# Image 0's gate product made at the scan's end, and new orders in the last stage

## What was changed

Image 0's z (six products of 128 x 512) is made by TensorE after its last scan row and before the engines meet, in PSUM banks 0 to 4 and 7. For that one PSUM tensor of eight banks is shared by the scan and the last stage. TensorE waits there for the readers of those banks. ScalarE begins the last stage with the six SiLUs on them, and the z of image 0 leaves the ring. Mean 1 moves to a bank of the ring. The orders of calls on all four engines of the last stage are laid anew; the sums, taps and averages that they call stay the same ones. The calls up to the first convolutions are shown, and the end of VectorE's.

```diff
 LATE = 5
+EARLY = ((0, 1, 2), (3, 4, 7))
...
@@ -522,7 +521,9 @@
                     head(c)
                     settle(eng, flags_ready, c + 1)
                     eng.reg_load(live_stop, flags[0:1, 2:3])
+                    eng.reg_alu(done, done, 1, ALU.add)
             eng.nop()
+            return eng.snap(done)
 
         ones = seg_mask[:, 1:SEG * SW:SW][:, None, :].broadcast_to([P, CT, SEG])
 
@@ -772,11 +773,23 @@
                     spread_c(at + 2)
                 add_up(last_job - 1)
                 add_up(last_job)
-
+                pe.reg_alu(rests_added, rests_added, NDIR, ALU.add)
+
+            rests_added = pe.alloc_register("rests_added")
+            pe.reg_mov(rests_added, 1)
             project_x(0)
             project_dt(0)
             pe.wait_ge(setup, CT + SETUP)
-            rows(pe, head, rest)
+            total, rests = rows(pe, head, rest), pe.snap(rests_added)
+            pe.wait_ge(pre_copied, CT * total + CT)
+            pe.wait_ge(xd_copied, 2 * total + 2)
+            pe.wait_ge(weighed[0], CT * total)
+            pe.wait_ge(rest_added, rests)
+            for half in range(2):
+                for c in range(CT):
+                    for k in range(MT):
+                        pe.matmul(t.banks[:, EARLY[half][c], :], t.w_in0[:, k, DI + c * P:DI + (c + 1) * P],
+                                  t.xz[:, k, half * NX:(half + 1) * NX], start=(k == 0), stop=(k == MT - 1))
 
         @block.vector
         def _(dve):
...
+    RING = ("z100 z101 z102 z110 z111 z112 l000 l001 l020 l021 l010 l011 z200 z201 z202 z210 z211 z212 l100 l101 l120 "
+            "z300 z301 z302 l121 z310 z311 z312 l110 l111 l200 l201 l220 l221 l210 l211 p2200 p2201 p2210 p2211 l300 l301 "
+            "l320 l321 l310 l311 p2000 p2001 p2010 p2011 p3200 p3201 p3210 p3211 p3000 p3001 p3010 p3011 p3100 p3101 "
+            "p3110 p3111").split()
...
-        mean_ps, var_ps = psum("mean_ps", [P, NX]), psum("var_ps", [P, NX])
-        out_banks = psum("out_ps", [P, MT, NX])
+        mean_ps, var_ps, out_banks, ring = t.banks[:, 0, :], t.banks[:, 1, :], t.banks[:, 2:4, :], t.banks[:, 4:6, :]
         out_ps = out_banks[0:MP, :, :]
-        ring = psum("ring", [P, 2, NX])
-        conv_ps = psum("conv_ps", [P, 2, ROWS, WW])
+        conv_ps = t.banks[:, 6:8, :].rearrange("p a (h w) -> p a h w", w=WW)
         group_ps = conv_ps[0:MP, 0, 0, 0:MT]
...
@@ -1063,10 +1074,10 @@
         last_out = conv_ps[0:MP, :, :, :].rearrange("p a h w -> p a (h w)")
 
         def mean_place(n):
-            return conv_bank[n % 2] if at_end(n) else mean_ps[:, :]
+            return ring[:, 1, :] if n == 1 else conv_bank[n % 2] if at_end(n) else mean_ps
 
...
+                if j > 1:
+                    act.wait_ge(ring_ready, z_at(j - 1, 1, CT - 1) + 1)
                 for k in range(MT):
                     act.activation(xz[:, k, :], x[:, k, j, :], ACT.Identity, bias=t.gn_offset[:, k, j:j + 1],
                                    scale=t.gn_rstd[:, k, j:j + 1]).then_inc(xz_ready, 1)
@@ -1222,6 +1234,9 @@
 
             def silu_z(j, half, *tiles):
                 for c in tiles:
+                    if j == 0:
+                        act.activation(gate[:, half, c, :], t.banks[:, EARLY[half][c], :], ACT.Silu).then_inc(early_read, 1)
+                        continue
...
             load_tables(SILU)
+            silu_z(0, 0, 0, 1, 2)
+            silu_z(0, 1, 0, 1, 2)
             squares(0)
+            normalise_for_z(1)
             squares(1)
-            silu_z(0, 0, 0)
-            squares(2)
             load_tables(EXP_AND_LN)
             reciprocal_std(0)
+            scale_output_weights()
             reciprocal_std(1)
             load_tables(SILU)
-            silu_z(0, 0, 1, 2)
-            scale_output_weights()
+            silu_z(1, 0, 0, 1)
+            squares(2)
+            silu_z(1, 0, 2)
             squares(3)
-            silu_z(0, 1, 0, 1)
             load_tables(EXP_AND_LN)
             reciprocal_std(2)
-            load_tables(SILU)
-            silu_z(0, 1, 2)
-            normalise_for_z(1)
-            load_tables(EXP_AND_LN)
+            group_sums(0)
+            squares(4)
             reciprocal_std(3)
             load_tables(SILU)
-            silu_z(1, 0, 0, 1)
-            group_sums(0)
-            silu_z(1, 0, 2)
-            silu_z(1, 1, 0)
+            silu_z(1, 1, 0, 1)
+            squares(5)
             group_squares(0)
-            squares(4)
-            normalise_for_z(2)
+            silu_z(1, 1, 2)
             load_tables(EXP_AND_LN)
             group_rstds(0)
...
             load_tables(SILU)
             silu_z(2, 0, 0, 1)
             group_squares(1)
             silu_z(2, 0, 2)
-            silu_z(2, 1, 0)
+            exchange(0, 1)
+            silu_z(2, 1, 0, 1)
             load_tables(EXP_AND_LN)
...
@@ -1446,7 +1454,9 @@
                 else:
                     pe.wait_ge(sum_y_done, 2 * (n - 2) + 2)
                     pe.wait_ge(centred, CT * n)
-                    if n == 4:
+                    if n == 2:
+                        pe.wait_ge(early_read, 1)
+                    if n == 2:
                         pe.wait_ge(shift_ready, 1)
                     last = pe.matmul(mean_place(n), avg, sum_y[:, half, :], start=True, stop=True)
                 last.then_inc(mean_ready, 1)
@@ -1455,11 +1465,15 @@
                 if at_end(n):
                     if n == END:
                         pe.wait_ge(ring_read, len(RING))
+                    if n < 2:
+                        pe.wait_ge(early_read, n + 3)
                     for k in range(CT):
                         pe.wait_ge(squared, CT * n + k + 1)
                         last = pe.matmul(var_place(n), avg, end_square(n % 2, k), start=(k == 0), stop=(k == CT - 1))
                 else:
                     pe.wait_ge(sum_square_done, 2 * (n - 2) + 2)
+                    if n == 2:
+                        pe.wait_ge(early_read, 2)
                     after(pe, log_done, n if n > 2 else 0)
                     last = pe.matmul(var_place(n), avg, sum_square[:, :], start=True, stop=True)
                 last.then_inc(var_ready, 1)
@@ -1468,6 +1482,10 @@
                 after(pe, xz_ready, MT * j)
                 for c in tiles:
                     item = z_at(j, half, c)
+                    if item == 0:
+                        pe.wait_ge(early_read, 2 * CT - 1)
+                    elif item == 1:
+                        pe.wait_ge(centred, 2 * CT)
                     after(pe, ring_read, item - 1)
                     for k in range(MT):
                         last = pe.matmul(ring[:, item % 2, :], t.w_in0[:, k, DI + c * P:DI + (c + 1) * P], xz[:, k, cols(half)],
...
             def shift_of_beta():
 
-                pe.wait_ge(centred, 4 * CT)
+                pe.wait_ge(early_read, 1)
                 for m in range(MT):
...
             mean(0)
             mean(1)
+            shift_of_beta()
+            variance(0)
+            z(1, 0, 0, 1)
             mean(2)
-            z(0, 0, 0)
-            variance(0)
             variance(1)
+            project_gate(0, 0)
+            z(1, 0, 2)
             mean(3)
-            z(0, 0, 1, 2)
-            shift_of_beta()
-            z(0, 1, 0, 1)
+            project_gate(0, 1)
             variance(2)
-            z(0, 1, 2)
-            project_gate(0, 0)
+            mean(4)
+            z(1, 1, 0, 1)
             variance(3)
-            z(1, 0, 0, 1)
-            project_gate(0, 1)
-            z(1, 0, 2)
-            z(1, 1, 0)
-            mean(4)
+            mean(5)
             group_means(0)
-            z(1, 1, 1)
-            mean(5)
+            project_gate(1, 0)
             z(1, 1, 2)
             group_variances(0)
-            project_gate(1, 0)
             variance(4)
             mean(6)
+            project_gate(1, 1)
+            project_local(0, 0, 0)
+            variance(5)
+            project_local(0, 0, 1)
+            project_local(0, TEN, 0)
             mean(7)
-            project_local(0, 0, 0, 1)
-            variance(5)
-            project_gate(1, 1)
-            project_local(0, TEN, 0, 1)
...
-                    dve.wait_ge(ring_read, z_at(j, half, k) + 1)
+                    if j == 0:
+                        dve.wait_ge(early_read, CT * half + k + 1)
+                    else:
+                        dve.wait_ge(ring_read, z_at(j, half, k) + 1)
...
@@ -1840,110 +1860,107 @@
             mixing_kernels()
             centre(0)
             centre(1)
+            add_shift()
+            scale(0, 0)
+            apply_gate(0, 0)
+            scale(0, 1)
+            apply_gate(0, 1)
             centre(2)
+            residual_gate(0, 0)
             centre(3)
-            scale(0, 0)
-            scale(0, 1)
-            apply_gate(0, 0)
-            add_shift()
-            scale(1, 0)
-            apply_gate(0, 1)
-            residual_gate(0, 0)
-            scale(1, 1)
```

(173 more changed lines are left out.)

108 lines of the change are left out of this document (44 added, 64 removed).

## What the kernel has to compute

```python
# block 0, _gn(x) goes in
xz = x @ W_in
x_val, z = (xz[..., :D_INNER], xz[..., D_INNER:])            # 384 channels each
xv = silu(depthwise 3x3 convolution of x_val + conv_b)
y = y1 + y2 + y3 + y4                                        # selective scans of xv: rows, columns, each both ways
mu = jnp.mean(y, axis=-1, keepdims=True)
var = jnp.mean(jnp.square(y - mu), axis=-1, keepdims=True)
y = (y - mu) * jax.lax.rsqrt(var + 1e-05) * gamma + beta
y = y.reshape(B, H, W, D_INNER) * jax.nn.silu(z)
x = x + y @ W_out
# block 1, _gn(x) goes in
local = depthwise 3x3 convolution of (x @ W_in + b_in)
mixed = 0.25 * (lr + rl + tb + bt) + local                   # moving averages of local in four directions
normed = (mixed - mu) * jax.lax.rsqrt(var + LN_EPS) * ln_g + ln_b
x = x + normed @ W_out + b_out
```

## The kernel as it stood

| what | before |
|---|---|
| time, median of 3 (range) | 630.81 us (628.39 to 631.09) |
| profiled execution: its own time, span | 628.81 us, 626.9 us |
| mean granted TensorE clock | 0.866 |
| busy: TensorE, VectorE, ScalarE, GpSimd | 525.8, 518.3, 341.1, 156.9 us |
| share of the span: TensorE, VectorE | 84%, 83% |

### One profiled run, no edit

The page is one execution under the profiler, slowest core; times in us unless marked ns, Lnnn a source line. Parts: engine busy times, 40 slices in busy tenths (PEclk is TensorE's granted clock), DMA queues, the critical chain, the costliest instruction groups (busy, mean ns, idle before and its releaser), DMA issues.

```text
span 626.9 us, 5075 instructions
## 1 busy us (share of the span) xinstructions
PE 525.8 (84%) x1464; PEld 262.0 (42%) x1464; DVE 518.3 (83%) x524; ACT 341.1 (54%) x512; POOL 156.9 (25%) x126
## 2 busy tenths in 40 slices
PE   6999999347479977437998899899999789778996
PEld 5444444223247743313443343344444444555542
DVE  2999999759796759997565799999899999999443
ACT  3446534366956706584869665833571843632440
POOL 6000000202486712025615320000620033215210
PEclk8999999766575556568998899999999999997999
DMA  9200000000000000008000000000000000010103
GB/s 243 70 1 0 1 1 0 0 0 1 1 1 0 0 5 0 1 0 202 0 1 1 0 0 1 1 0 0 2 1 0 2 0 0 1 50 1 50 9 93
DMA packets 3749, 11.52 MB, mean 18 GB/s; under 512 B 412, under 2 KB 808, under 8 KB 3720
## 3 DMA queue, kind: packets, MB, share of 16 engines
q1 hardware_dynamic: 2960, 9.87, 5.9%
q10 hardware_dynamic: 760, 1.30, 0.8%
HBM read 8.02 MB, written 3.15 MB: 18 GB/s over the span
## 4 chain that ended last, share of the span: by engine, by line
PE 25%; DVE 22%; issue 4%; ACT 3%; DVEq 0%; ACTq 0%
DVE y L1747 11%; PE t_out_ps L1482 8%; PE t_ring L1473 5%; PE t_conv_ps L1542 2%; PE t_ring L1531 2%; DVE t_ema_h L1753 2%; DVE t_ema_w L1753 2%; PE t_conv_ps L1445 2%; PE t_conv_ps L1582 1%; DVE y L1715 1%; PE t_mean_ps L1451 1%; DVE u L1828 1%; PE t_conv_ps L1503 1%; PE t_out_ps L1460 1%; DVE y L1723 1%
## 5 line engine op out<-in xcount | busy, mean ns | idle before, releaser
L1747 DVE SCALAR_TENSOR_TENSOR y<-t_pad,inner_params,y 128x1024 f32<-128x1024 f32 x64 | 92.6, 1452 | 1.6
L1482 PE MATMUL t_out_ps<-y,inner_params 128*96 128x512 f32 x180 | 81.7, 604 | 2.9 <-DVE y L1731 1.8
L265 DVE SCALAR_TENSOR_TENSOR u<-c_pad,inner_params,u 128x1024 f32<-128x1024 f32 x64 | 82.2, 1284 | 2.2
L1542 PE MATMUL t_conv_ps<-t_pad,t_diag 128*128 128x512 f32 x144 | 62.6, 592 | 0.0
L1100 POOL TENSOR_TENSOR t_sum_y<-y 128x512 f32<-128x512 f32 x12 | 21.3, 1774 | 160.5 <-DVE y L1811 137.4
L196 PE MATMUL c_conv<-c_ten_pad,c_diag 128*128 128x512 f32 x128 | 55.9, 593 | 0.0
L1482 PEld LDWEIGHTS t_out_ps<-y,inner_params 128*96 128x96 f32 x180 | 29.4, 166 | 49.9 <-issue 47.4
L1531 PE MATMUL t_ring<-t_xn,model_params 96*128 96x512 f32 x96 | 44.5, 609 | 3.6 <-ACT t_pad L1238 2.2
L1473 PE MATMUL t_ring<-xz,model_params 96*128 96x512 f32 x96 | 43.7, 596 | 3.5 <-ACT t_gate L1228 3.5
L185 PE MATMUL c_ring<-xn,model_params 96*128 96x512 f32 x96 | 44.8, 625 | 0.9 <-ACT xn L382 0.9
L550 POOL TENSOR_TENSOR ssm_drive<-ssm_drive,ssm_dtu 128x528 f32<-128x528 f32 (+1 forms) x15 | 38.4, 2561 | 25.7 <-DVE ssm_drive L905 25.7
(11 more groups left out here) (191 smaller groups left out, 1029.2 us busy)
## 6 DMA issues: line engine op xcount, KB each, us to landing
u<-in_x SPq DMA_DIRECT2D x4, 768.0 KB, 9.8
xn<-in_x SPq DMA_DIRECT2D x3, 768.0 KB, 15.3
out<-u SPq DMA_DIRECT2D x3, 768.0 KB, 4.3
inner_params<-in_inner_params SPq DMA_DIRECT2D x1, 769.0 KB, 8.5
out<-u SPq DMA_DIRECT2D x2, 384.0 KB, 3.0
model_params<-in_model_params ACTq DMA_DIRECT2D x2, 288.0 KB, 8.2
xn<-in_x ACTq DMA_DIRECT2D x1, 384.0 KB, 5.3
xn<-in_x SPq DMA_DIRECT2D x1, 384.0 KB, 4.8
```

The source lines that it names most:

```text
L265: dve.scalar_tensor_tensor(out, window, t.conv_w0[:, c, k:k + 1], out, ALU.mult, ALU.add).then_inc(taps_done[c], 1)
L1482: last = pe.matmul(place[:, m, :], w[:, k, m * MP:(m + 1) * MP], part(b, half, k), start=(k == 0), stop=(k == CT - 1))
L1542: last = pe.matmul(conv_ps[:, half, :, :], diag[:, k, :], pad[TEN][:, half * ROWS + di:(half + 1) * ROWS + di, dj:dj + WW], start=(k == 0) ...
L1747: dve.scalar_tensor_tensor(here, window, t.conv_w1[:, c, k:k + 1], here, ALU.mult, ALU.add).then_inc(taps_done[c], 1)
```

## Forecast, written ahead of the run

It took a chain through TensorE to bound the kernel from the scan's end to block 1's first convolution; 11 us won, net of the late meeting, less 1 us for a longer end, gave 620.8 us, range 614 to 628.5.

## On the chip

Change in run time: +1.6%.

The changed kernel takes 639.61 us (median of 4, 638.16 to 640.88) where the kernel before takes 629.98 us beside it: a ratio of 1.0163, 95% interval 1.014 to 1.0185. It is about 10 us slower. The profiled execution took 638.16 us, with a span of 636.3 us and a mean granted clock of 0.862.

The account below looks back on a forecast made before the run.

Parts of the forecast that it names:

- z starts at about 276 us, loses some clock and ends at 287 to 289, so the meeting is 4 to 6 us late: Before the engines meet: early z outlasts TensorE's idle time, so the meeting, at 283.3 us before, loses 4 to 6 us.
- 10.8 us of TensorE leave the chain behind the meeting: Between meeting and first convolution: moving six z products, 24 passes, takes 10.8 us of TensorE out of the binding chain.
- Walking the new orders, image 0's second residual comes at 319 us and the first convolution at 348 to 350: Last stage, with durations of before: residual from 327.0 to near 319 us, convolution from 360.2; 11 us won net.
- One microsecond off for a longer end: End of the kernel: one TensorE projection more after VectorE's last convolution takes 1 us off the gain.
- The premise that both engines are full from 360 us on, so that an earlier start ends earlier: Convolution phase: VectorE and TensorE both full from 360 us, so an earlier start should end about as much earlier.
- It gets slower if z runs at half clock throughout and the new orders win less than the meeting loses: 635 us: Slower case: meeting 13 us late, waits in the convolution phase; about 635 us. Slower by over 0.5% had chance 0.10.

## Review

### Why the prediction was wrong

It said 620.8 us, faster; the kernel takes 639.6 us, slower by 1.6%. The main cause of the measured outcome is the place of z, the gate product of image 0: its 24 passes ahead of the engines' meeting between scans and last stage hold it back by 5.5 us, and taking them out of the last stage gives nothing back. Two runs show it. With the early passes added to the kernel before and nothing else changed but the counts that they wait by, so that z is made twice, it took 636.88 us against 628.40 (ratio 1.0122, 1.01 to 1.0145). With z made early only, in the orders of before, it took 637.70 against 628.12 (1.0129, 1.0091 to 1.0168). What the two have between them is the removal of z from the last stage, 24 passes or 10.8 us of TensorE at full clock, with what goes with it (the six SiLUs first, four table loads fewer, PSUM banks shared between the stages). The two times differ by 0.8 us, and the intervals leave room for about 3 us, not for 10.8. In both runs the stretch from the end of image 0's taps (the multiply-adds of its convolutions) to the end of the kernel took what it took before (240.9 and 240.8 us, 241.1 before), so the late meeting was not won back there. The meeting accounts for 5.5 us of the 9.4 us of span that the changed kernel lost; 0.4 us arose up to image 0's taps and 3.5 us behind them, and the cause of these 3.5 stays open.

- *z starts at about 276 us, loses some clock and ends at 287 to 289, so the meeting is 4 to 6 us late.* This held, mechanism and size: 275.70 us, 12.83 us long, meeting at 288.8 instead of 283.3. In the two runs above the meeting was 7.7 and 8.3 us late, 1.4 and 1.2 of it by VectorE's own later end of the scan. The meeting's delay is paid by all engines; the loads of x are issued behind it too, at 288.80 instead of 283.27 us.

- *10.8 us of TensorE leave the chain behind the meeting.* This is the step that failed. TensorE was full from 293 to 330 us and the chain of waits ran through the z products, with 36.8% of the stretch from 283 to 330 us on their line (17.3 us, of which 10.4 are image 0's z and the rest image 1's):

```profile
by line: PE t_ring L1473 36.8%; PE t_out_ps L1482 21.9%; PE t_conv_ps L1445 16.1%; PE t_out_ps L1460 11.0%; PE t_mean_ps L1451 4.2%; DVE y L1713 4.0%; PE t_var_ps L1464 3.7%; PE t_mean_ps L1552 2.0%; issue 0.4%
```

That was true of the chain that ended last, but another one joins it at the first projection of the gate: sums, a mean, the variances and the next mean, then centring, scale and gate on VectorE. The projection started 28.8 us after the meeting before, and 28.0 us after it with z made early alone. There the chain that ended last holds no z between the meeting and this projection (start us, us, what; the projection is the last line):

```profile
300.95 1.91 PE banks L1462 x2
302.85 6.04 PE banks L1473 x12
308.89 0.87 PE banks L1462 x2
...
309.86 1.75 DVE y L1730
...
317.85 1.76 DVE y L1749
...
319.65 8.02 PE banks L1501 x12
```

TensorE turned the free time into waits, of 3.95 us ahead of the first of these lines and 5.84 us ahead of the last, and its clock fell: the variances took 6.24 us instead of 5.32, and the projection 8.02 instead of 5.32, with a granted clock of 0.67 of full speed over it, where it had been 1.00. VectorE's gate ahead of it took 4.09 us instead of 2.07. With z made twice the projection started 31.6 us after the meeting, so against that run 3.6 us were won there, but at the end of image 0's taps nothing was left of them (104.7 us from the meeting, 103.7 with z made twice). So the share of the critical chain on a line was read as what its removal would give. The Trainium skill, page "TensorE: Matmul & The Clock Gate", Part 1, says that the gated clock has two levels, 1.2 and 2.4 GHz, by how busy the engine has been; eight z passes of the changed kernel that took 6.93 us behind a wait, at a granted clock of 0.53, where eight took 3.60 us in a full stretch, agree.

- *Walking the new orders, image 0's second residual comes at 319 us and the first convolution at 348 to 350.* They came at 325.6 and 367.0 us. The walk used durations of before for operations that now stand elsewhere. It names no load: the load of x, 9.49 us from the meeting on, now stood in the chain that ended last, ScalarE waited 3.98 us for it, and eight z passes behind it ran 6.93 us instead of 3.60. With image 1's load put first the wait was 1.08 us and the kernel still took 639.03 us, so this alone was not the loss. It names no GpSimd either: scale and gate of image 1's first half took 5.21 and 5.08 us, where all others up to the end of the taps took 2.06 to 2.08 but one (3.08, with a GpSimd sum beside it). Meanwhile GpSimd summed nearly without a break, at 1.59 to 1.72 us a sum where it had taken 1.27 just before:

```profile
330.30 1.61 POOL L1113 TENSOR_TENSOR t_sum_y<-t_sum_y,y 128x512 f32<-128x512 f32 x1
331.86 1.72 POOL L1119 TENSOR_TENSOR t_sum_square<-t_square 128x512 f32<-128x512 f32 x1
333.65 1.59 POOL L1121 TENSOR_TENSOR t_sum_square<-t_sum_square,t_square 128x512 f32<-128x512 f32 x1
335.21 1.71 POOL L1111 TENSOR_TENSOR t_sum_y<-y 128x512 f32<-128x512 f32 x1
```

Behind them TensorE waited 6.80 us for the gate and then needed 8.35 us for a projection. The kernel before had the same kind of overlap (4.13 and 4.90 us), but there other work stood between the two slow operations, and in the new order they follow each other. The Trainium skill, page "GPSIMD Engine Reference", section "1. Specifications", lists GpSimd's SBUF interfaces as shared with VectorE, with contention for VectorE instructions of two SBUF inputs; the gate's 5.08 against 2.07 us agrees, though no run moved the GpSimd work to prove it. How much the new orders win up to the taps is not known better than this: nothing in the changed kernel (102.9 us from the meeting, 102.5 before), 2.5 us in the run that has these orders up to there and the old ones behind (100.0).

- *One microsecond off for a longer end.* Behind image 0's taps the changed kernel takes 244.6 us instead of 241.1, 3.5 us more. I sized this too small. What it consists of stays open: with the old orders put back for this part the median was 637.05 us, 2.6 us less, within overlapping intervals, but that run took 244.2 us behind the taps as well, with eight passes at half clock, as the run with half of z early did with old orders throughout (244.3). The premise that both engines are full from 360 us on, so that an earlier start ends earlier, was read from 420 to 440 us; from 480 to 580 us the kernel before had VectorE busy 98 to 99% and TensorE 72 to 92%.

- *It gets slower if z runs at half clock throughout and the new orders win less than the meeting loses: 635 us.* The time lies on that side without the first condition. By its length (12.83 us, 10.8 at full clock) about 5 of 24 passes ran at half clock; what did it was that z's removal and the new orders won next to nothing. (24 passes at half clock, 21.6 us from 276 us, would have made the meeting 14 us late, not the 13 of the prediction.)

Two more runs bound the cause. With z's block moved behind the meeting, the meeting was on time and the kernel took 641.75 us, so a meeting on time alone wins nothing back. VectorE then waited 12.14 us for the first mean: z as one block is paid for on either side of the meeting. With only half of z early, the meeting was half a microsecond late, the taps of image 0 ended at the same microsecond as before, and the kernel took 633.15 us against 628.40: there too the removed passes gave nothing, and eight later passes ran 3.3 us longer. So a loss of 3 to 5 us can arise with the meeting almost on time. Half clock behind a wait goes with it, but no run shows that as its cause.

### What to carry to other kernels

Ask of work on the critical chain how long the next chain is that joins it, and count only the difference as gain; a full engine whose products stand between those of others may be filling waits. Work moved ahead of a meeting of all engines is priced at how late it makes the meeting, and in the two runs that kept the old orders behind it that price was not won back by the end. To know at little cost whether a piece of work is free where it stands, make it in both places, as here, and compare with the kernel that makes it only in the new one.

### What the runs showed of the hardware

Taking work from TensorE can slow what is left. With waits of 3.2 to 6.8 us in front of it, a projection of 12 passes took 6.9 to 8.4 us instead of 5.3 in the kernels with early z or new orders, and in one case a wait of 2.31 us instead of 1.33 went with eight passes at 6.96 us instead of 3.67. A wait of 1.82 us in front of a projection went with 7.09 us in the kernel before and with 5.39 us where z was made twice, and one of 2.41 us with 5.39 us in the changed kernel and with 7.09 us where image 1's load came first, so the length of the last wait alone does not tell the clock.

VectorE and GpSimd were slow together. Three gate operations of 128 x 512 took 5.08 us in all with GpSimd's sums beside them and 2.07 us without, and these sums took 1.59 to 1.72 us each where 1.27 us had been enough just before.
